# A decoder layer with an FP4 feed-forward: the product of up and silu goes to a buffer in SBUF instead of staying in place in PSUM

## The edit

The product is written to a new buffer `h_f` of 704 values per partition in SBUF. The maximum of the blocks and the division read it there. TensorE's wait ahead of up is now for the product of the tile before, no longer for its division; the product waits for the division of the tile before, since there is one `h_f`, and for tile 0 it takes over the wait for the attention's last product with the values, because `h_f` lies where the probabilities were.

```diff
         xn_h, magic_h, hq = [[carve(FF) for i in range(2)] for _ in range(3)]
+        h_f = carve(FF)
...
                         if has(-1) and i == 1:
-                            pe.wait_ge(F.h_steps.sem, F.h_steps.value(n - 1, 4))
+                            pe.wait_ge(F.h.sem, F.h.value(n - 1, 1))
...
-                h = ps_u[:, :, 0:HALF]
+                h = halves(h_f)
                 if has(-1):
                     dve.wait_ge(F.h_steps.sem, F.h_steps.value(n - 1, 3))
                     if has(-3):
                         dve.wait_ge(F.hq.sem, F.hq.value(n - 3, 1))
-                    if not has(-2):
-                        dve.wait_ge(A.o_ps.sem, A.o_ps.at(NS * GROUPS))
                     nc.vector.tensor_tensor(
                         halves(xn_h[1 - par]).rearrange("p b (c n) -> p b c n", n=BLK),
                         h.rearrange("p b (c n) -> p b c n", n=BLK),
...
                     dve.wait_ge(F.u_ps.sem, F.u_ps.value(n, 1))
-                    nc.vector.tensor_tensor(h, h, halves(sg[:, :]), ALU.mult).then_inc(F.h.sem, 1)
+                    if has(-1):
+                        dve.wait_ge(F.h_steps.sem, F.h_steps.value(n - 1, 4))
+                    else:
+                        dve.wait_ge(A.o_ps.sem, A.o_ps.at(NS * GROUPS))
+                    nc.vector.tensor_tensor(h, ps_u[:, :, 0:HALF], halves(sg[:, :]), ALU.mult).then_inc(F.h.sem, 1)
```

## What the kernel has to compute

```python
def fp4_quant_dequant(x):
    """Blockwise FP4 (E2M1) quantize + dequantize along the last dim."""
    xb = x.reshape(shape[:-1] + (shape[-1] // BLOCK, BLOCK))
    scale = jnp.max(jnp.abs(xb), axis=-1, keepdims=True) / 6.0
    scale = jnp.maximum(scale, jnp.float32(1e-12))
    xn = xb / scale
    idx = jnp.searchsorted(_MID, jnp.abs(xn))
    q = _GRID[idx] * jnp.sign(xn) * scale
    return q.reshape(shape)
...
gate = fp4_linear(x, w_gate)      # x: 4 x 1024 x 256, w_gate and w_up: 704 x 256
y = fp4_linear(x, w_up)
h = jax.nn.silu(gate) * y
return fp4_linear(h, w_down)      # w_down: 256 x 704
```

## The kernel as it stood

| | before |
|---|---|
| median of 3 runs | 795.02 us (792.16 to 796.82) |
| profiled execution | 794.62 us |
| its span in the profile | 792.7 us |
| busy over the span: TensorE, VectorE, ScalarE, GpSimd | 86%, 74%, 63%, 53% |
| 600 to 780 us, busy of 180.00 us: TensorE, VectorE, ScalarE, GpSimd | 175.26, 148.46, 123.64, 151.40 us |
| granted TensorE clock, 600 to 780 us | 0.98 |

### Profiler output for the unedited kernel

How to read it: one execution, slowest core, us unless ns; L and a number is a source line. 1 busy time by engine, 2 the same in 40 slices (tenths; PEclk the granted TensorE clock), 3 DMA queues, 4 the chain that set the end, 5 groups by cost and what they waited for, 6 DMA issues and landing times.

```text
span 792.7 us, 16983 instructions
## 1 busy us (share of the span) xinstructions
PE 682.6 (86%) x5935; PEld 404.7 (51%) x5948; DVE 586.3 (74%) x1248; ACT 500.4 (63%) x767; POOL 418.4 (53%) x426
## 2 busy tenths in 40 slices
PE   4369899689899978999999889986679999999985
PEld 2124456356555544444444334443347777777763
DVE  3166588588898897887888978555559888888872
ACT  3015477457777765665686677865567777777761
POOL 4602244243445373050242843347879888888883
PEclk9558799899999999999999999998899999999997
DMA  3733456554566346446246242212212211121211
GB/s 111 127 67 120 92 109 136 145 120 128 92 137 147 98 95 133 103 91 142 93 101 161 82 96 70 81 60 86 80 60 65 63 55 60 60 60 60 60 41 33
DMA packets 83660, 73.62 MB, mean 93 GB/s; under 512 B 13321, under 2 KB 82953, under 8 KB 83468
## 3 DMA queue, kind: packets, MB, share of 16 engines
q1 hardware_dynamic: 83596, 72.77, 37.8%
HBM read 45.26 MB, written 26.85 MB: 91 GB/s over the span
## 4 chain that ended last, share of the span: by engine, by line
PE 60%; DVE 12%; ACT 8%; issue 8%; DMA 5%; POOL 4%; SPq 3%; ACTq 0%; POOLq 0%; DVEq 0%
PE psum L718 11%; PE psum L719 10%; PE psum L720 10%; PE psum L815 4%; DVE nmax L1565 4%; PE psum L910 3%; PE psum L908 3%; PE psum L1040 3%; PE psum L933 2%; DMA area_b<-q_d 2%; ACT area_f L1279 2%; PE psum L850 1%; PE psum L734 1%; DVE xT_lo L1531 1%; PE psum L914 1%
## 5 line engine op out<-in xcount | busy, mean ns | idle before, releaser
L1565 DVE TENSOR_REDUCE nmax<-psum 128x2 f32<-128x308 f32 (+4 forms) x368 | 206.9, 604 | 83.2 <-PE psum L823 55.8
L1279 ACT ACTIVATE area_f<-psum 128x1024 f32<-128x1024 f32 x128 | 131.9, 1030 | 42.4 <-PE psum L850 22.6
L1883 POOL TENSOR_SCALAR_AFFINE_SELECT area_f<-area_f 128x1024 f32<-128x1024 f32 x64 | 77.5, 1211 | 125.2 <-ACT area_f L1279 125.0
L718 PE MATMUL psum<-w_f,fT_hi 128*128 128x352 bf16 x256 | 81.3, 318 | 13.2 <-DVE fT_lo L1697 6.5
L719 PE MATMUL psum<-w_f,fT_hi 128*128 128x352 bf16 x256 | 81.2, 317 | 0.0
L720 PE MATMUL psum<-w_f,fT_lo 128*128 128x352 bf16 x256 | 81.1, 317 | 0.0
L815 PE MATMUL psum<-k_rows,area_b 48*128 48x256 bf16 (+3 forms) x512 | 45.6, 252 | 30.6 <-DMA k_rows<-k_d 12.4
L1288 ACT ACTIVATE area_f<-psum 128x512 f32<-128x512 f32 x96 | 57.1, 595 | 17.6 <-PE psum L875 17.2
L718 PE MATMUL psum<-w_hi,hT_hi 128*128 128x256 bf16 x192 | 55.2, 288 | 11.6 <-DVE area_f L1675 11.6
L1984 POOL TENSOR_TENSOR area_f<-area_f 128x704 f32<-128x704 f32 x32 | 53.6, 1674 | 8.8 <-ACT area_f L1371 8.7
L1297 ACT COPY oT_raw<-psum 128x512 f32<-128x512 f32 x64 | 37.5, 587 | 31.1 <-PE psum L910 22.2
(11 more groups left out here) (202 smaller groups left out, 1847.4 us busy)
## 6 DMA issues: line engine op xcount, KB each, us to landing
area_b<-q_d SPq DMA_DIRECT2D x96, 128.0 KB, 5.3
area_f<-x_d SPq DMA_DIRECT2D x16, 512.0 KB, 4.0
area_f<-in_x SPq DMA_DIRECT2D x8, 512.0 KB, 3.8
q_d<-q_hi SPq DMA_DIRECT2D x16, 256.0 KB, 2.2
q_d<-q_lo SPq DMA_DIRECT2D x16, 256.0 KB, 2.5
area_f<-in_x SPq DMA_DIRECT2D x16, 256.0 KB, 4.4
x_d<-area_f SPq DMA_DIRECT2D x16, 256.0 KB, 3.4
x_d<-area_f SPq DMA_DIRECT2D x8, 512.0 KB, 3.1
```

What stands on the lines that cost most here:

```text
L718: nc.tensor.matmul(out, wh, xh, start=start and i == 0, stop=False)
L1279: nc.scalar.activation(probs[g % 4][:, 0:2, :], ps_t[:, 0:2, :], ACT.Exp).then_inc(A.probs.sem, 1)
L1565: nc.vector.tensor_reduce(nmax[s % 2][:, tt, j, g0:g0 + np_], ps_r[:, j, 0:np_ * wide].rearrange("p (g n) -> p g n", n=wide), X, ALU.max, ...
L1883: nc.gpsimd.affine_select(diagonal, diagonal, [[0, 4], [SPAN, 2], [0, 2], [1, SPAN]], ALU.is_ge, 0.0, base=0, channel_multiplier=-1).then_ ...
```

## Expected

A loop through division, ScalarE and GpSimd, 7.91 us a tile, was to replace TensorE's 6.67 us as the bound; some 25 tiles losing 1.24 us each, 31 us, gave 826 us or a little less. Predicted: 824 us, 796 to 836.

## On the chip

Run time went up by 3.2%.

The changed kernel takes 820.85 us (819.01 to 822.54, 4 runs) against 795.92 us (792.16 to 798.10, 4 runs): a ratio of 1.0318, 95% interval 1.0271 to 1.0365. The profiled execution took 820.21 us, its span is 818.5 us.

The account below looks back on a forecast made before the run.

Parts of the forecast that it names:

- The main cause: Division with both operands in SBUF: it and GpSimd exclude each other, so it waits for GpSimd's subtraction to end; slower 0.80.
- a loop over three engines: Division to absolute value, ScalarE, GpSimd's add and subtraction, next division: 7.91 us a tile against TensorE's 6.67 us.
- A loose reading: Old trace: the division, 707.97 to 708.86, was said to run undisturbed across GpSimd's add and subtract, 707.42 to 709.10.
- The scaling that can't slip in ahead: Short VectorE scaling, wholly in SBUF: itself held by GpSimd's add, it cannot slip in ahead.
- No gain from TensorE's earlier release: Second half of up waits only for the product; TensorE has no wait there to lose, so no gain was counted.
- the loop's size: Loop per tile: 0.21 + 3.38 + 1.75 + 1.68 + 0.89 = 7.91 us, so some 25 tiles lose 1.24 us each, 31 us.
- the first tiles: First token tiles, outside the some 25 that lose 1.24 us each: they were to lose about none.

## Review

### Why the prediction was right in its cause and off in its terms

**The main cause.** The division of the hidden values by their block scales used to read h from PSUM and the reciprocals from SBUF; after the change it reads both from SBUF, and VectorE then can't run it while GpSimd runs an instruction of its own. Its mean went from 0.89 to 1.86 us, and a tile from 6.67 to 7.50 us. With the reciprocals moved to PSUM and TensorE's old wait put back the kernel took 797.27 us; with the same waits and the reciprocals in SBUF, 821.8 us. So the place of these 44 values makes 24.5 us, about the whole of the loss (795.92 to 820.85 us). With GpSimd's subtraction on half of the columns it took 800.7 us, and the division 1.13 us, 0.75 us of them after the subtraction's end, as in the full case. The Trainium skill, "SBUF — State Buffer", section "SBUF: two separate sides", says that a VectorE instruction with two SBUF inputs and a GpSimd instruction that reads SBUF exclude each other for a whole instruction; the trace agrees on both sides, with the division held at 1.86 us and GpSimd's multiplication behind it at 1.89 instead of 1.39 us.

**Why 0.97 us more in one instruction sets the time.** TensorE had been the bound, busy 175.26 of 180 us, and VectorE had idle time left. The held division closes a loop over three engines, as forecast: division, ScalarE's three passes, GpSimd's add, its subtraction, and the division of the next tile, which must wait for that subtraction. The loop, 7.50 us, is longer than TensorE's 6.67 us for a tile. With the subtraction 0.75 us shorter the loop was 6.75 us, 0.75 shorter too.

**A loose reading.** The forecast let the old division run across GpSimd's add and subtraction, undisturbed. It ran from 707.97 to 708.86, inside the subtraction (707.42 to 709.10) alone, as the add had ended at 707.34. The argument doesn't hang on it.

**The scaling that can't slip in ahead.** It was forecast that the short scaling before the division is held by GpSimd's add, so that the division always comes behind the subtraction. In the changed kernel the scaling lasts 0.78 us in the mean (0.17 unhindered) and ends just as the subtraction starts; from there the reciprocal's 0.43 us makes the division too late. No run took this hold away, so what the division would do without it is open.

**No gain from TensorE's earlier release.** Right: with the old wait put back the kernel took 821.8 us (1.0312 of the kernel before), with the new one 820.85 us (1.0318).

**The step that failed: the loop's size.** The prediction summed 7.91 us, 0.21 + 3.38 + 1.75 + 1.68 + 0.89. Measured, from one division's end to the next, it is 0.12 + 3.19 + 1.76 + 1.68 + 0.75 = 7.50 us. ScalarE's part is 0.19 us shorter (its passes follow one another with less waiting) and starts 0.09 us sooner, and of a held division only 0.75 us lie behind its release, not all 0.89. So 24 tiles lost 19.6 us, not the 31 us forecast for some 25.

**The other step that failed: the first tiles.** They were to lose about nothing. The way from tile 0's product to tile 7's took 3.5 us more, 3.2 of them behind tile 1's product (61.9 for 58.8 us; with the reciprocals in PSUM 59.0). There GpSimd also rounds the last of attention's output, and holds the division with that too: a multiplication of 1.93 us, started at 587.93, made tile 4's division last 2.06 us. The product of tile 0 was 1.4 us late and the last tiles lost 1.3 us. These 6.2 us made up for part of the 11 us counted too much, so it is in part luck that the total came out near: 820.85 us for 824 us forecast. What tile 0's 1.4 us is worth stays open: with its moved wait taken away the kernel took 821.53 us, no less, and the traces of the six kernels put that product anywhere between 525.3 and 530.1 us.

### What to carry to other kernels

Before a PSUM operand of a VectorE operation is copied or redirected to SBUF, look at the other operand: if that one lies in SBUF too and GpSimd is busy at the time, expect the two engines to take turns, as the division did here. Keeping even the small operand, 44 values, in PSUM was enough to avoid it (797.27 us for 821.8). In a profile, look for it in the length of an instruction and not in the idle time: compare its minimum with its mean, and its end with the ends of GpSimd's instructions.

### What the runs showed of the hardware that was not expected

The hold doesn't appear as a wait: the held time is booked as busy, 1.86 us for an instruction that took 0.83 and 0.87 us where nothing held it (tiles 3 and 0), so VectorE looked busier (168.53 for 148.46 us) while it did less. It works in both directions and goes by who starts first: a division that started 0.03 us ahead kept its 0.87 us and stretched GpSimd's instruction from 2.35 to 3.06 us. A held division ended 0.75 us after its release, sooner than the shortest one that wasn't held took from its start (0.83 us). Reading from SBUF instead of PSUM by itself brought next to nothing where it could be compared: the maximum over 704 values took 0.886 us from SBUF and 0.891 us from PSUM.
